# Two layers of attention and routed experts on one core: a longer ring for fetched results, a later end for the experts, a new order at the start of layer 1

## The chip, the core and the metric

The kernel runs on one core of a Trainium2 chip. Its engines are TensorE (PE, matrix products; PEld are its weight loads), VectorE (DVE), ScalarE (ACT), GpSimd (POOL) and SyncE (SP), which issues most of the DMAs. Each runs its own list of instructions in order and waits for others by semaphores. The metric is the time of one execution on the device in microseconds.

## What is computed

Two layers, each an attention and a routed feed-forward side by side on the normalised input, 4096 tokens of 256 channels, all results added to the input:

```python
x = L0_attn_x                                  # (2, 2048, 256)
xn = _layernorm(x)
x = x + _L0_attn_ref(xn, ...) + _L0_ffn_ref(xn, ...)
xn = _layernorm(x)
x = x + _L1_attn_ref(xn, ...) + _L1_ffn_ref(xn, ...)
```

Attention has 16 heads and a causal mask in both layers. Layer 1's has a second, linear attention part, computed in the kernel's last stage. Layer 0's feed-forward has 4 experts with a norm inside each, takes the two best experts of each token and normalises the weighted sum:

```python
top2_w, top2_idx = jax.lax.top_k(g, 2)
top2_out = jnp.take_along_axis(expert_out, idx, axis=-2)
out = jnp.sum(top2_out * top2_w[..., None], axis=-2)
return layer_norm(out, on_g, on_b)
```

Layer 1's has 8 experts, of which each token takes two, and a shared one that all tokens pass; its weighted sum is added to the shared result without a norm.

## The kernel before

It has five stages: a preparation, layer 0, a middle stage (projection, sum and norm between the layers, and layer 1's queries and keys), layer 1 and a final stage. Both layers are built by `stage_layer`. Between stages all engines meet.

A layer is attention and experts interleaved by a planner, the class `Plan`. It is given lanes of steps (`attention_lanes`, `maximum_lanes`, `route_lanes`, `expert_lanes0` or `expert_lanes1`, `combine_lanes0` or `combine_lanes1`), each with a cost, the steps that it needs and the engine. `arrange` plays them through and writes down one order for each engine; the engines then work through that order, whatever the real times are. Experts may take at most a share of TensorE: `LATEST` says at which share of attention's work the experts are to be through.

Attention goes over 8 units (4 heads of one batch entry). A unit has four rows g = 0 to 3 of 512 queries, and row g has 4(g + 1) steps over 128 keys each, so 40 steps a unit. A step is four score products (one a head), an exponential of each on ScalarE (`layer_probs`), for the last four steps of a row a causal mask on GpSimd (`causal`, the AFFINE_SELECT on `layer_probs`), and a value step of products into `layer_sums`. Names as (7,2,8) are unit, row and step. At the end of a row VectorE takes the sums (`sums_out`), TensorE turns them, VectorE divides (`turn_out`) and SyncE stores y. Ahead of the scores the `peaks` products and their maxima on VectorE (`layer_max`, `layer_peaks`) give each query its shift.

The experts work on slots. VectorE chooses and numbers (`choose`, `route`: top two, coefficients at line 1427, slot numbers). SyncE loads rows (`row`), GpSimd scatters each to two slots (`scatter`, DMA_INDIRECT into xs, ring of four), SyncE loads each slot's weights (`fetch`) and rows, TensorE multiplies, and results are stored to ys.

Then the combine chain runs, a tile of 128 tokens at a time, 32 tiles. GpSimd fetches each token's two results back (`gather`, two DMA_INDIRECT a tile into `pair_y`), VectorE weighs and adds them (`mix`, lines 1513 and 1514 in layer 0, 1505 and 1506 in layer 1). In layer 0 it takes the moments (`out_stats`), GpSimd the root (`out_rstd`, `layer_orstd`), VectorE normalises (`out_norm`, lines 1528 and 1529) and SyncE stores. In layer 1 `ff_x` holds the shared result, loaded by SyncE ahead of the mix and stored behind it. `pair_y` and `ff_x` have two buffers, and the moments and the root of layer 0 one:

```python
if t >= 2:
    pool_e.wait_ge(mixed, t - 1)
```

At the start of layer 1 SyncE loads unit 0's queries and keys, the first token group `XT`, the rest of unit 0, the second group, then unit 1 (24 loads), then the values of unit 0 (`staged`, which GpSimd copies into V with a pause for a column of ones), and then the first four rows. GpSimd sets up constants meanwhile, among them two rows of ones in KZ0 and KZ1 (lines 1283 and 1299).

## Time and profile before

| | us |
|---|---|
| median of 3 runs | 2921.47 (2918.95 to 2923.04) |
| the profiled execution | 2919.8, its span 2918.1 |
| TensorE busy | 2570.7 (88%) |
| VectorE busy | 2300.2 (79%) |
| ScalarE busy | 1576.3 (54%) |
| GpSimd busy | 678.6 (23%) |
| layer 0's attention and experts | about 203 to 1390 |
| layer 1's | about 1587 to 2740 |

The page names the engines' shares over the whole span; those are means over stages with different limits. The windows give the same for any stretch, with the granted TensorE clock (PEclk, as a share of full speed) and the DMA share. The timeline shows single instructions with the idle time ahead of each and what ended it, in brackets.

### The profile page before, as it was taken

How to read it: one execution, taken by the hardware profiler on the slowest of the kernel's cores; microseconds unless marked ns; L12 is line 12 of the kernel's file. 1: busy time of each engine (PE TensorE's matmuls, PEld its weight loads, DVE VectorE, ACT ScalarE, POOL GpSimd, SP SyncE). 2: the span in 40 equal slices, each digit the busy share in tenths (PEclk: the TensorE clock that was granted, in tenths of full speed). 3: DMA queues.
4: the chain of work that ended last, by engine and by line, in shares of the span. 5: the costliest groups of instructions: out<-in, count | busy, mean ns of one | idle time of the engine just before them, and what ended most of it. 6: DMA issues, size and time to landing. Idle time of an engine off the chain costs nothing. (4 is left out here: it accounts for less than half of the span.)

```text
span 2918.1 us, 50432 instructions
## 1 busy us (share of the span) xinstructions
PE 2570.7 (88%) x16541; PEld 1272.2 (44%) x16658; DVE 2300.2 (79%) x5728; ACT 1576.3 (54%) x3344; POOL 678.6 (23%) x862
## 2 busy tenths in 40 slices
PE   3548999999999999985575799999999999998699
PEld 2422454544444444421453233444454544552387
DVE  4868888888888887875487898888888888886466
ACT  1424666666766667764233145556666666666311
POOL 3247010101010101264212450000101010106554
PEclk8869999999999999998798699999999999999899
DMA  7574454534343333122696731220335352514664
GB/s 252 201 228 150 130 180 138 161 122 142 95 134 98 113 105 116 62 85 71 205 285 205 215 127 34 59 70 34 86 100 133 100 137 84 141 42 151 186 186 131
DMA packets 408909, 386.30 MB, mean 132 GB/s; under 512 B 108754, under 2 KB 362355, under 8 KB 407635
## 3 DMA queue, kind: packets, MB, share of 16 engines
q1 hardware_dynamic: 395490, 347.62, 39.4%
q0 software_dynamic: 13168, 35.55, 3.9%
q8 instruction: 132, 2.16, 0.3%
q14 instruction: 119, 0.97, 0.1%
HBM read 245.93 MB, written 137.12 MB: 131 GB/s over the span
## 5 line engine op out<-in xcount | busy, mean ns | idle before, releaser
L1357 ACT ACTIVATE layer_probs<-layer_score 128x512 f32<-128x512 f32 (+3 forms) x2560 | 1260.4, 534 | 795.5 <-PE layer_score L1583 674.7
L1436 DVE TENSOR_REDUCE layer_peaks<-layer_max 128x1 f32<-128x512 f32 x1536 | 974.6, 682 | 116.1 <-PE layer_max L1616 101.5
L1583 PE MATMUL layer_score<-layer_QT,layer_KZ 98*128 98x512 bf16 (+7 forms) x2485 | 796.8, 352 | 56.1 <-ACT layer_probs L1357 40.9
L1616 PE MATMUL layer_max<-layer_KZ,layer_QT 128*128 128x512 bf16 (+6 forms) x2518 | 763.1, 354 | 62.4 <-DMA layer_KZ<-kp 21.8
L1600 PE MATMUL layer_sums<-layer_probs,layer_V 128*32 128x512 f32 (+3 forms) x5120 | 574.2, 544 | 19.9 <-POOL layer_probs L1315 19.2
L1439 DVE CUSTOM_DVE_ANT_0 layer_max<-layer_max,layer_reach 128x128 f32<-128x128 f32 (+3 forms) x1024 | 483.4, 512 | 105.5 <-PE layer_max L1616 95.7
L1583 PEld LDWEIGHTS layer_score<-layer_QT,layer_KZ 128*128 128x128 bf16 (+1 forms) x2560 | 227.0, 97 | 522.8 <-ACT layer_probs L1357 348.6
L1315 POOL TENSOR_SCALAR_AFFINE_SELECT layer_probs<-layer_probs 128x512 f32<-128x512 f32 x256 | 164.4, 644 | 1132.9 <-ACT layer_probs L1357 1132.2
L1616 PEld LDWEIGHTS layer_max<-layer_KZ,layer_QT 128*128 128x128 bf16 (+1 forms) x2560 | 242.5, 98 | 415.7 <-DVE layer_peaks L1436 102.4
L1600 PEld LDWEIGHTS layer_sums<-layer_probs,layer_V 128*32 128x32 f32 x5120 | 118.7, 109 | 255.3 <-issue 188.1
L1685 PE MATMUL layer_work<-layer_w,layer_hT 128*128 128x256 f32 x536 | 158.6, 382 | 0.7 <-DVE layer_hn L1495 0.6
L1320 POOL TENSOR_TENSOR layer_hrstd<-layer_hve,layer_half 128x1 f32<-128x1 f32 x67 | 36.3, 541 | 507.6 <-DVE layer_hve L1489 507.5
L1338 POOL DMA_INDIRECT layer_pair_y<-ys,layer_slot_of x128 | 124.6, 973 | 102.0 <-DVE layer_acc L1514 46.5
L1439 DVE DVE_READ_ACCUMULATOR2_ANT layer_peaks<- 128x1 f32 x1024 | 142.4, 139 | 0.4
L1328 POOL DMA_INDIRECT xs<-layer_row_x,layer_slot_of x128 | 123.9, 968 | 66.2 <-DMA layer_row_x<-xn 33.4
L1667 PE MATMUL layer_work<-layer_w,layer_XT 128*128 128x512 f32 x268 | 137.5, 595 | 0.0
L2227 DVE TENSOR_TENSOR final_at<-final_prod_b,final_causal 128x1024 f32<-128x1024 f32 x64 | 75.4, 1219 | 50.6 <-PE final_prod_b L2310 50.6
L1685 PEld LDWEIGHTS layer_work<-layer_w,layer_hT 128*128 128x128 f32 x536 | 97.5, 190 | 30.5 <-issue 1.5
L1369 ACT ACTIVATE layer_hT<-layer_work,layer_ln 128x128 f32<-128x128 f32 x268 | 101.2, 466 | 6.4 <-PE layer_work L1677 4.4
L2275 ACT COPY final_yT<-final_out_b 128x256 f32<-128x256 f32 x32 | 11.9, 372 | 137.7 <-PE final_out_b L2348 137.7
L452 PE MATMUL prep_pT<-ident,prep_xn 128*128 128x128 f32 x64 | 15.7, 426 | 59.0 <-ACT prep_KT L426 37.5
L1470 DVE COPY layer_sumsT<-layer_sums 128x512 f32<-128x512 f32 x64 | 43.9, 686 | 20.0 <-PE layer_sums L1600 19.6
(282 smaller groups left out, 2766.5 us busy)
## 6 DMA issues: line engine op xcount, KB each, us to landing
layer_w<-in_L_ffn_w SPq DMA_DIRECT2D x134, 512.0 KB, 4.2
xs<-zeros SPq DMA_DIRECT2D x36, 256.0 KB, 3.8
layer_QT<-qp SPq DMA_DIRECT2D x48, 192.0 KB, 5.1
layer_KZ<-kp SPq DMA_DIRECT2D x48, 192.0 KB, 5.2
layer_eg<-in_L_ffn_experts_gate SPq DMA_DIRECT2D x72, 128.0 KB, 2.2
layer_eu<-in_L_ffn_experts_up SPq DMA_DIRECT2D x72, 128.0 KB, 2.3
layer_ed<-in_L_ffn_experts_down SPq DMA_DIRECT2D x72, 128.0 KB, 2.2
layer_slot_x<-xs SPq DMA_DIRECT2D x18, 512.0 KB, 4.7
```

What stands on the lines that cost most here:

```text
L1315: nc.gpsimd.affine_select(out=edge, in_=edge, compare_op=ALU.is_ge, fill=0.0, base=0, pattern=[[0, 4], [1, P]], channel_multiplier=-1).the ...
L1328: nc.gpsimd.indirect_dma_start(d[f"xs{layer}"], at, row_x[ring][:], None).then_inc(scattered[ring], 16)
L1338: nc.gpsimd.indirect_dma_start(pair_y[t % 2][:, j, :], None, d[f"ys{layer}"], at).then_inc(gathered[t % 2], 16)
L1357: nc.scalar.activation(probs[:, m // 4 % QUADS, j, q0:TOK], score_b[m % SCORE_BANKS][:, q0:TOK], ACT.Exp)\
L1369: last = nc.scalar.activation(hT[n % 2][:, k], src[:, k * P:(k + 1) * P], ACT.Relu, bias=gain[:, 1, k:k + 1], scale=gain[:, 0, k:k + 1])
L1436: nc.vector.tensor_reduce(peaks[:, 4 * t + j, ch:ch + 1], max_b[k % MAX_BANKS][:], AX_X, ALU.max)\
L1439: nc.vector.tensor_tensor_reduce(max_b[k % MAX_BANKS][:, 0:w], max_b[k % MAX_BANKS][:, 0:w], reach[:, TOK - w:TOK], 1.0, MASKED, ALU.add, ...
L1583: nc.tensor.matmul(dst[:, q0:TOK], keys, queries, start=True, stop=True).then_inc(score_full, 1)
L1600: last = nc.tensor.matmul(sums_b[SLOT * j:SLOT * (j + 1), q0:TOK], V[u % 2][:, kt, SLOT * j:SLOT * (j + 1)], probs[:, q % QUADS, j, q0:TOK ...
L1616: nc.tensor.matmul(dst[:, 0:w], queries, keys, start=True, stop=True).then_inc(peak_full, 1)
L1667: last = nc.tensor.matmul(bank(("norm", n))[:], XT[n % 2][:, k], w1[n % WEIGHT_RING][:, k, :], start=k == 0, stop=k == KC - 1)
L1685: last = nc.tensor.matmul(bank(("slot taken", n))[:, 0:C], hT[n % 2][:, k], w2[n % WEIGHT_RING][:, k, :], start=k == 0, stop=k == PARTS - 1)
```

## The change

It has four edits.

- The ring of fetched results goes from two to four buffers in both layers, in layer 1 that of `ff_x` too (the new ones lie in expert weights that are no longer needed then, so their loads also wait for the last slot to be stored). Moments and root of layer 0 get two sets.
- `LATEST` goes from 0.86 to 0.9 in layer 0 and from 0.9 to 0.93 in layer 1.
- At the start of layer 1 SyncE loads unit 0's values ahead of the first token group, and the first four rows ahead of unit 1.
- The ones of KZ1 are copied by ScalarE from KZ0, behind its first exponential, and no longer set by GpSimd.

The diff's core; what is left out renames `t % 2` to `t % PAIR_RING` in the same way on VectorE and SyncE:

```diff
-LATEST = {0: 0.86, 1: 0.9}
+LATEST = {0: 0.9, 1: 0.93}
 ROWS_RING = 4
+PAIR_RING = 4
 SLOT_RING = 4
...
-        put("sp", "pair", ("pair", (1, part)), 2.5 if turns == 1 else 6.0, [], ("pair", 1, part), lands=12.0)
+        put("sp", "pair", ("pair", (1, part)), 2.5 if turns == 1 else 6.0, [] if turns == 1 else [("row", ROWS_RING - 1)],
+            ("pair", 1, part), lands=12.0)
...
-        put("pool", "gather", ("gather", (t,)), 2.6, [("slot stored", S.S0 - 1)] + done("mixed", t - 2), ("gathered", t), lands=2.5)
+        put("pool", "gather", ("gather", (t,)), 2.6, [("slot stored", S.S0 - 1)] + done("mixed", t - PAIR_RING), ("gathered", t), lands=2.5)
         put("dve", "mix", ("mix", (t,)), 0.9, [("gathered", t)] + done("normed", t - GT), ("mixed", t))
-        put("dve", "out_stats", ("out_stats", (t,)), 0.85, [("mixed", t)] + done("normed", t - 1), ("varied", t))
+        put("dve", "out_stats", ("out_stats", (t,)), 0.85, [("mixed", t)] + done("normed", t - 2), ("varied", t))
         put("pool", "out_rstd", ("out_rstd", (t,)), 0.6, [("varied", t)], ("out_rstd", t))
...
-        put("sp", "ff", ("ff", (t,)), 0.6, [("stored_ff", S.G - 1)] + done("stored_mix", t - 2), ("ff", t), lands=2.5)
-        put("pool", "gather", ("gather", (t,)), 2.6, [("slot stored", S.G * S.KC + slots // GT - 1, 1)] + done("mixed", t - 2),
+        put("sp", "ff", ("ff", (t,)), 0.6, [("stored_ff", S.G - 1), ("slot stored", S.G * S.KC + slots // GT - 1, 1)] + done("stored_mix", t - PAIR_RING),
+            ("ff", t), lands=2.5)
+        put("pool", "gather", ("gather", (t,)), 2.6, [("slot stored", S.G * S.KC + slots // GT - 1, 1)] + done("mixed", t - PAIR_RING),
...
-        pair_y = [sb(f"pair_y{n}", [P, 2, C]) for n in range(2)]
+        pair_y = [sb(f"pair_y{n}", [P, 2, C])[:] for n in range(PAIR_RING if stack else 2)]
...
+            omv, ove, orstd = ([sb(f"{name}{n}", [P, w]) for n in range(2)]
+                               for name, w in (("omv", 2), ("ove", 1), ("orstd", 1)))
...
+            pair_y += [eg[0][:, 2 * n:2 * (n + 1)].rearrange("p i k f -> p i (k f)") for n in range(2)]
...
+            ff_x = [sb(f"ff_x{n}", [P, C])[:] for n in range(2)] + [eu[0][:, n].rearrange("p k f -> p (k f)") for n in range(2)]
...
             else:
+                load_values(0)
                 load_group(0)
                 load_pair(0, 1)
...
-                elif kind == "values":
+                elif kind == "values" and (stack or args[0]):
                     u, = args
...
+                        for n in range(2):
+                            sp.wait_ge(slot_stored[n], 16 * S.S1 // GT)
+                            apart(sp, tick)
...
-            if not stack:
-                pool_e.wait_ge(reach_set, 2)
-                apart(pool_e, tick)
-                nc.gpsimd.memset(KZ[1][M_ROWS, :, :], 1.0).then_inc(setup, 1)
-                pool_e.wait_ge(setup, 2)
-                apart(pool_e, tick)
...
-                    if t >= 2:
-                        pool_e.wait_ge(mixed, t - 1)
+                    if t >= PAIR_RING:
+                        pool_e.wait_ge(mixed, t - PAIR_RING + 1)
...
+            if not stack:
+                act.wait_ge(setup, 1)
+                nc.scalar.copy(KZ[1][M_ROWS, :, :], KZ[0][M_ROWS, :, :]).then_inc(setup, 1)
```

How it moves instructions, at three places. TensorE around the last expert product of layer 0 (`layer_w_0` by `layer_hT`); `layer_max` are maxima, `layer_score` scores, `layer_sums` value steps, `layer_sumsT` the turn at the end of a row. Before:

```order
L1583 MATMUL layer_score<-layer_QT,layer_KZ 128x512
L1616 MATMUL layer_max<-layer_KZ,layer_QT 128x512
L1685 MATMUL layer_work<-layer_w_0,layer_hT 128x256
L1583 MATMUL layer_score<-layer_QT,layer_KZ 128x512
L1616 MATMUL layer_max<-layer_KZ,layer_QT 128x256
L1583 MATMUL layer_score<-layer_QT,layer_KZ 128x512
L1616 MATMUL layer_max<-layer_KZ,layer_QT 128x256
L1600 MATMUL layer_sums<-layer_probs,layer_V 32x512 x8
L1583 MATMUL layer_score<-layer_QT,layer_KZ 128x512 x2
```

and now:

```order
L1591 MATMUL layer_score<-layer_QT,layer_KZ 128x384
L1608 MATMUL layer_sums<-layer_probs,layer_V 32x128 x4
L1591 MATMUL layer_score<-layer_QT,layer_KZ 128x384
L1693 MATMUL layer_work<-layer_w_0,layer_hT 128x256
L1591 MATMUL layer_score<-layer_QT,layer_KZ 128x384
L1645 MATMUL layer_work<-ident,layer_sumsT 128x128 x4
L1591 MATMUL layer_score<-layer_QT,layer_KZ 128x256
L1608 MATMUL layer_sums<-layer_probs,layer_V 32x512 x4
L1591 MATMUL layer_score<-layer_QT,layer_KZ 128x256 x2
L1608 MATMUL layer_sums<-layer_probs,layer_V 32x384 x4
L1591 MATMUL layer_score<-layer_QT,layer_KZ 128x256
L1591 MATMUL layer_score<-layer_QT,layer_KZ 128x128 x4
```

What moved: before, maxima still stand beside scores behind the last expert product, 36 in all, with 196 scores and 51 value steps; now none, with 153 scores and 40 value steps, which are unit 7's. In layer 1 the last expert product had 154 scores, 41 maxima and 40 value steps behind it, and now 109, 2 and 29.

GpSimd at the end of layer 0, whose gathers (`pair_y`), roots (`orstd`) and masks (`probs`) stand in one order. Before:

```order
L1338 DMA layer0_pair_y0<-ys0,layer0_slot_of 128x256 x2
L1315 AFFINE_SELECT layer0_probs<-layer0_probs 128x4x128
L1342 TENSOR_TENSOR layer0_orstd<-layer0_ove,layer0_half 128x1
L1315 AFFINE_SELECT layer0_probs<-layer0_probs 128x4x128 x2
L1338 DMA layer0_pair_y1<-ys0,layer0_slot_of 128x256 x2
L1315 AFFINE_SELECT layer0_probs<-layer0_probs 128x4x128
L1342 TENSOR_TENSOR layer0_orstd<-layer0_ove,layer0_half 128x1
L1338 DMA layer0_pair_y0<-ys0,layer0_slot_of 128x256 x2
L1342 TENSOR_TENSOR layer0_orstd<-layer0_ove,layer0_half 128x1
L1338 DMA layer0_pair_y1<-ys0,layer0_slot_of 128x256 x2
L1342 TENSOR_TENSOR layer0_orstd<-layer0_ove,layer0_half 128x1 x6
```

and now:

```order
L1342 DMA layer0_pair_y2<-ys0,layer0_slot_of 128x256 x2
L1347 TENSOR_TENSOR layer0_orstd0<-layer0_ove0,layer0_half 128x1
L1342 DMA layer0_pair_y3<-ys0,layer0_slot_of 128x256 x2
L1347 TENSOR_TENSOR layer0_orstd1<-layer0_ove1,layer0_half 128x1
L1347 TENSOR_TENSOR layer0_orstd0<-layer0_ove0,layer0_half 128x1
L1347 TENSOR_TENSOR layer0_orstd1<-layer0_ove1,layer0_half 128x1
L1347 TENSOR_TENSOR layer0_orstd0<-layer0_ove0,layer0_half 128x1
L1319 AFFINE_SELECT layer0_probs<-layer0_probs 128x4x128 x2
L1347 TENSOR_TENSOR layer0_orstd1<-layer0_ove1,layer0_half 128x1
L1347 TENSOR_TENSOR layer0_orstd0<-layer0_ove0,layer0_half 128x1
L1319 AFFINE_SELECT layer0_probs<-layer0_probs 128x4x128 x2
L1347 TENSOR_TENSOR layer0_orstd1<-layer0_ove1,layer0_half 128x1
```

What moved: the masks of the last row stood between the last four tiles' gathers, and now stand behind all 32 tiles' gathers and 29 roots. The first mask of row 2 has 20 gathers and 14 roots ahead of it and, since the first gather, 6 masks. In layer 1 the mask (7,2,8) stands behind 11 gathers (16 before) and (7,3,12) behind 31 (29 before).

SyncE at the start of layer 1. Before, the end of unit 1's loads, and what follows them:

```order
L1087 DMA layer1_KZ1<-kp 16x4x1536
L1099 DMA layer1_staged<-xn1 128x16x64
L1160 DMA layer1_row_x0<-xn1 128x256
L1160 DMA layer1_row_x1<-xn1 128x256
L1160 DMA layer1_row_x2<-xn1 128x256
L1160 DMA layer1_row_x3<-xn1 128x256
L1109 DMA layer1_XT0<-xnT1 128x2x512
L1099 DMA layer1_staged<-xn1 128x16x64
```

and now, behind unit 0's first part,

```order
L1093 DMA layer1_KZ0<-kp 16x4x512
L1105 DMA layer1_staged<-xn1 128x16x64
L1115 DMA layer1_XT0<-xnT1 128x2x512
L1091 DMA layer1_QT0<-qp 16x4x1536
L1093 DMA layer1_KZ0<-kp 16x4x1536
```

and behind unit 0's second part:

```order
L1093 DMA layer1_KZ0<-kp 16x4x1536
L1115 DMA layer1_XT1<-xnT1 128x2x512
L1167 DMA layer1_row_x0<-xn1 128x256
L1167 DMA layer1_row_x1<-xn1 128x256
L1167 DMA layer1_row_x2<-xn1 128x256
L1167 DMA layer1_row_x3<-xn1 128x256
L1091 DMA layer1_QT1<-qp 16x4x512
L1093 DMA layer1_KZ1<-kp 16x4x512
```

What moved: the values of unit 0 (`staged`) go ahead of the first token group, from behind 50 loads to behind 12; the four rows go ahead of unit 1's 24 loads. What follows them all, the second values, a group and the weights, stays there.

## Rows read from the trace of the kernel before

**Rows 1.** Windows: length, busy PE PEld DVE ACT POOL, PEclk, DMA share, GB/s

```profile
1222.50:1366.00 143.50, 113.37 (x637) 29.31 (x644) 95.65 (x246) 93.44 (x194) 86.72 (x105) 0.93 0.27 82
...
2400.00:2600.00 200.00, 198.20 (x1393) 101.56 (x1392) 167.55 (x427) 130.76 (x266) 13.67 (x21) 1.00 0.34 96
...
2628.40:2740.60 112.20, 89.51 (x527) 25.11 (x523) 60.85 (x132) 72.50 (x149) 71.64 (x78) 0.95 0.51 152
```

**Rows 2.** Timeline, both layers' ends: start, us, engine, line, what [idle <-releaser]

```profile
1365.64 0.32 SPq L1131 DMA_DIRECT2D y<-layer_y  x1
...
1389.69 0.48 DVE L1529 SCALAR_TENSOR_TENSOR layer_fo<-layer_fo,layer_orstd,ong 128x256 f32<-128x256 f32 x1
...
1395.17 2.02 SPq L1805 DMA_DIRECT2D mid_yg<-y  x4
...
2738.36 0.32 SPq L1131 DMA_DIRECT2D y<-layer_y  x1
...
2740.31 0.32 SPq L1211 DMA_DIRECT2D ff<-layer_ff_x  x1
```

**Rows 3.** Timeline of GpSimd, combine chain of layer 0

```profile
1222.56 1.03 POOL L1338 DMA_INDIRECT layer_pair_y<-ys,layer_slot_of  x1 [11.23 <-DMA ys<-layer_slot_y]
...
1304.79 0.99 POOL L1338 DMA_INDIRECT layer_pair_y<-ys,layer_slot_of  x1 [2.30 <-DVE layer_acc L1514]
...
1373.07 0.96 POOL L1338 DMA_INDIRECT layer_pair_y<-ys,layer_slot_of  x1 [0.30 <-issue]
...
1374.04 0.59 POOL L1342 TENSOR_TENSOR layer_orstd<-layer_ove,layer_half 128x1 f32<-128x1 f32 x1
```

**Rows 4.** Windows of the moved work; then the maxima left behind each

```profile
1220.40:1251.70 31.30, 27.95 (x145) 7.04 (x145) 26.16 (x68) 20.78 (x45) 22.14 (x27) 0.89 0.31 89
...
2625.40:2655.60 30.20, 27.50 (x164) 8.53 (x162) 28.14 (x61) 19.91 (x46) 20.40 (x23) 1.00 0.45 137
...
L1616 PE MATMUL layer_max<-layer_KZ,layer_QT x11: 379/379/389, 1252.3 to 1272.8; 128*128 128x512 bf16 x11
...
L1616 PE MATMUL layer_max<-layer_KZ,layer_QT x6: 377/381/389, 2656.0 to 2662.9; 96*128 96x512 bf16 x6
```

**Rows 5.** Timeline of GpSimd, masks (7,2,8) and (7,2,10) with (7,2,11)

```profile
1307.62 0.63 POOL L1315 TENSOR_SCALAR_AFFINE_SELECT layer_probs<-layer_probs 128x512 f32<-128x512 f32 x1
...
1313.72 1.42 POOL L1315 TENSOR_SCALAR_AFFINE_SELECT layer_probs<-layer_probs 128x512 f32<-128x512 f32 x2
```

**Rows 6.** Timeline of GpSimd, tail of layer 1

```profile
2628.42 1.00 POOL L1338 DMA_INDIRECT layer_pair_y<-ys,layer_slot_of  x1 [1.42 <-DMA ys<-layer_slot_y]
...
2688.98 0.85 POOL L1315 TENSOR_SCALAR_AFFINE_SELECT layer_probs<-layer_probs 128x512 f32<-128x512 f32 x1
...
2726.07 0.63 POOL L1315 TENSOR_SCALAR_AFFINE_SELECT layer_probs<-layer_probs 128x512 f32<-128x512 f32 x1 [1.78 <-ACT layer_probs L1357]
```

**Rows 7.** Timelines, a window and SyncE waits at the start of layer 1

```profile
1600.84 6.92 POOL L1299 MEMSET layer_KZ<- 2x8192 bf16 x1 [0.15 <-POOL layer_reach L1294]
...
1601.32 6.58 DVE L1427 TENSOR_SCALAR layer_coef<-layer_slot_x 128x256 f32<-128x256 f32 x1
...
1602.00:1607.00 5.00, 3.16 (x6) 1.01 (x5) 5.00 (x1) 1.19 (x2) 5.00 (x1) 0.89 1.04 225
...
1628.54 1.04 POOL L1308 COPY layer_V<-layer_staged 128x1024 f32<-128x1024 f32 x1 [20.78 <-DMA layer_staged<-xn]
...
1652.37 0.98 POOL L1328 DMA_INDIRECT xs<-layer_row_x,layer_slot_of  x1 [11.51 <-DMA layer_row_x<-xn]
...
SPq L101 <- POOL layer_V L1308: 1.9, 1, 1.9
...
1655.44 1.94 PE L1600 MATMUL layer_sums<-layer_probs,layer_V 128*32 128x512 f32 x8 [5.36 <-POOL layer_probs L1315]
```

**Rows 8.** Gathers of layer 0 (ns min/median/max); landing of all gathers (us)

```profile
L1338 POOL DMA_INDIRECT layer_pair_y<-ys,layer_slot_of x64: 942/962/1212, 1222.6 to 1373.1; - x64
...
DMA to landing us min/median/max: 2.7/2.8/3.9
```

50 lines of the change are left out of this document (25 added, 25 removed).

## The prediction

> **What bounds the kernel now.** I read the windows by stage first, then the timelines of the two places where a layer ends and of the one where layer 1 begins. Well inside a layer TensorE is the bound: 198.2 of 200 us are busy [rows 1]. Once the experts are done only attention and the fetching back of routed results are left, and no engine is full: TensorE 113 of 143.5 us and GpSimd 87 in layer 0, 90 and 72 of 112.2 in layer 1 [rows 1]. There two chains run side by side, and the stage ends with the later one.
>
> In layer 0 attention is over at 1365.64, when its last result is stored, but the combine chain (gather, mix, moments, root, norm) goes on to 1389.69 + 0.48 = 1390.2, and the next stage issues its first load at 1395.17 [rows 2]. So 24.5 us belong to the combine chain alone. In layer 1 the two end together: last y store at 2738.36, last combined store at 2740.31 [rows 2].
>
> Why the chain is slow: a new gather waits 2.30 us for the mix of two tiles before [rows 3], and a root is queued behind that gather while VectorE waits for the root. 32 tiles fill 1390.2 - 1222.6 = 167.6 us [rows 2, 3], 5.24 a tile. GpSimd's own work a tile is less: 0.96 + 0.30 + 0.95 us for two gathers with the gap between them, a root of 0.59 and a gap of 0.16, which is 2.97 us; without a root 2.52 [rows 3].
>
> **Part 1, four buffers and two sets of moments.** With four buffers a gather waits for a mix four tiles back, and in the new order each root stands behind a gather whose mix is long done. GpSimd then runs without a pause, at 2.97 us a tile in layer 0 and 2.52 in layer 1. VectorE has two mixes, two norms, each some 0.48 us [rows 2], and three shorter moment steps a tile, nearly as much, so 2.97 is a floor that VectorE may raise. As the combine was 24.5 us late in layer 0, that is what there is to win from this part alone. No instruction is added to the chain.
>
> **Part 2, experts end later.** By the order, the last expert product of layer 0 now stands behind 43 more scores, 36 more maxima and 11 more value steps. Attention then keeps one whole unit (8 units in all) without experts. In the trace these 43 scores took 31.3 us, with 27.95 us of TensorE busy, and 11 of the maxima came after [rows 4]. At some 0.22 us each these add 2.4 us: at most 30.4 us of work; busy time in a loose stretch is overstated, so I take 28.5 us (26 to 30.5). So the experts end 28.5 us later, and attention, whose last unit begins at once behind them, ends 31.3 - 28.5 = 2.8 us earlier. In layer 1 it is 45 scores, 39 maxima and 11 value steps: 30.2 us, 27.5 busy, 6 maxima left [rows 4], again 28.5 us, and attention gains 1.7.
>
> The price is that every gather starts 28.5 us later and that GpSimd has to do in the attention of one unit what it had longer for. It also masks attention's diagonal blocks (causal), in order, between the gathers.
>
> **Layer 0, summed.** First gather 1222.56 + 28.5 = 1251.1. Before the mask of the block (7,2,8) the new order has 20 gathers, 14 roots and 6 masks: 20 x 2.52 + 14 x 0.45 (a root takes the place of part of a gap) + 6 x 0.6 = 60.3, so 1311.4. Attention would want it at 1307.62 - 2.8 = 1304.8 [rows 5]: it waits. Masks, two gathers and two roots later the fourth mask of that row is done at about 1320.8, where it was done at 1313.72 + 1.42 = 1315.1 [rows 5]. That is 5.7 us late, and attention has 12 full steps after it in which GpSimd (10 gathers, 13 roots, three of them with no gather beside them: 31.5 us, to 1352.3) is ahead again. So attention ends at 1365.64 + 5.7 = 1371.4, with the last norm just before it. Stage end 1390.2 to 1371.4: **-19 us**. If GpSimd were never late, attention alone would set 1362.8, -27.5; with 0.15 us more a tile, -14.
>
> **Layer 1, summed.** First gather 2628.42 + 28.5 = 2656.9 [rows 6]. Eleven gathers, then the first mask of row 2: 2656.9 + 27.7 = 2684.6. Four gathers stand between that mask and the fourth, done at 2698.0; it was done at 2688.98 + 0.85 = 2689.8 [rows 6]. Attention is 8 us late. Sixteen more gathers, 40.3 us, stand ahead of the first mask of the last row: 2697.9 + 40 = 2737.9, where it was 2726.07 [rows 6]. Then the last gather pair (2.5) and three more masks, the last of which waits for exponentials behind the first value step: about 2743.1, and 3.6 us more to the last y, as now (masks end 2734.8, store 2738.36). The last store goes out at 2746.7 and not at 2740.31 [rows 2]: **+6.3 us**. Bounds: 0 if the moved work is only some 24 us and attention does not wait twice, +10 at 0.1 us more a gather. Here the two edits work against each other: 64 gathers of 1.26 us need 80.6 us, and after the experts attention has 82 us left.
>
> **Layer 1, start.** SyncE's queue has the values ahead of the first group, four rows ahead of unit 1's 24 loads. One 6.92 us memset goes from GpSimd to a copy on ScalarE, which is idle there. In the trace VectorE's conversion of the gate to coefficients takes 6.58 us, exactly inside that memset [rows 7]; without it some 0.4. But the two gate steps behind it wait for a tanh of the first group's products, and that group's load now comes 0.5 MB later in a stretch where the DMA engines are full (share 1.04, 225 GB/s) [rows 7]: some 2 us late. So VectorE's routing starts 0 to 2 us earlier, not 6.
>
> The Trainium skill has both sides of this, in SBUF — State Buffer, Who interferes with whom: a VectorE tensor_scalar may take a port pair that GpSimd also uses, one engine waits for the other's whole instruction, and ScalarE has ports of its own. By that rule the trace agrees: 6.58 us beside a memset of 6.92. By the rule alone the start would be worth 6 us; the sum does not take that.
>
> GpSimd waits 20.78 us for the values before its first scatter, at 1628.54; SyncE in turn waits 1.9 us for GpSimd's copy of them [rows 7]. Both go. What is late next is row 4, behind the expert weights in SyncE's queue: GpSimd waits 11.51 us for it, to 1652.37, and a value step on TensorE 5.36 us behind that, to 1655.44 [rows 7]. SyncE does the same transfers as before ahead of row 4, so it gains its 1.9 us and little more, and the scatters now share the full DMA engines earlier. **-2 us**; bounds +2 (the 1 MB of earlier scatters displaces the weights) and -6 (the stall of 5.36 goes).
>
> **Sum.** -19 + 6.3 - 2 = -14.7 us. The profiled execution took 2919.8 us (span 2918.1) and the median of the runs shown is 2921.47, 1.7 above it. So 2905.1 on the profile's scale and **2906.8 us** for the median.
>
> **Rivals.**
> - *GpSimd is never late for attention* (less moved work, masks at the right moments). Layer 0 gains 27.5. In layer 1 the 32 pairs and 8 masks alone end at 2656.9 + 84.7, and with 3.8 us for the last landing and mix at 2745.4: +5. With the start -24.5: 2897. For it: GpSimd idles for 40% of both tails now. Against it: by the count above it is behind in row 2 already.
> - *The pace a tile hardly falls* (slower side). If buffers are not what holds the chain but the hand-over between GpSimd and VectorE, the later end of the experts is paid in full. With a pace p in layer 1, masks included, and p + 0.6 in layer 0, the stages end at 2656.9 + 32p + 3.8 (the last landing, 2.8 [rows 8], and mix) and at 1251.1 + 32(p + 0.6) + 5 (with moments and norm too), and all told the change is 64p - 196.5 us. My forecast is p near 2.7; it turns at **3.07**. Layer 1's pace is now (2740.3 - 3.8 - 2628.4) / 32 = 3.38, which gives +20: 2941. For it: VectorE's work is nearly GpSimd's in layer 0, and a gather took up to 1.212 us, median 0.962 [rows 8], while both engines worked. Against it: the waits named in the trace are for a mix two back, and that dependency is gone.
> - The Trainium skill (the same page, A bandwidth-pool intuition that's wrong) has a rule that would bring about this rival: a DMA prepared on GpSimd that takes 620 ns alone took 3100 beside a VectorE copy. What it would do here is lengthen each gather as VectorE's mixes move closer. The trace does not agree so far: none of 64 gathers exceeds 1.212 us [rows 8].
> - *The gain and the loss cancel*: GpSimd at 3.15 us a tile in layer 0 and 2.75 in layer 1. Then -12 and +12, the start -2: 2919, within 0.2%.
>
> **Chances.** Forecast 0.53, with a range of its own from 2896 to 2916; GpSimd never late 0.22; cancelling 0.12; slower 0.10; the rest 0.03. The predicted time is the likeliest case's. The range, 2892 to 2919.5, takes in the first two, with their bounds, and the edge of the third. Faster by over 0.2% (5.8 us, about what a measurement can tell here) 0.80; same 0.11; slower 0.09.
>
> **What would show it.** In the changed profile: gathers of layer 0 without a wait for a mix, some 3 us a pair with its root; the last layer-0 store near 1371 and the next stage's loads near 1376; the masks of rows 2 and 3 starting right behind a gather, with TensorE waiting for them. In layer 1 first gather near 2656 less what was won before, and 90 us from there to the stage's end. The coefficient step at the start of layer 1 at 0.4 us; the first scatter at about 1621; row 4 two us earlier. It is wrong if TensorE's work in the middle of the layers changes, which I cost at nothing as the same products fill the same 99%: each per cent there would be 20 us.

## The result and the profile after

The changed kernel takes 2905.98 us (median of 6 runs, 2903.19 to 2911.01), the one before 2920.22 (6 runs, 2918.95 to 2923.04): a ratio of 0.9947, interval 0.9937 to 0.9957. That is 14.2 us less; forecast were 14.7. The profiled execution has a span of 2901.5, which is 16.6 less than that of the kernel before. The forecast time was right to a microsecond, but the profiles and the experiments show that the terms behind it were not.

Windows of the changed kernel, for the ends of both layers and the middle of layer 1 (length, busy time of PE, PEld, DVE, ACT and POOL with instructions, granted PE clock, DMA share, GB/s), beside [rows 1]:

```profile
1252.90:1381.00 128.10, 89.99 (x469) 22.76 (x469) 86.83 (x236) 72.58 (x151) 96.38 (x110) 0.84 0.37 104
2384.00:2584.00 200.00, 198.41 (x1392) 99.12 (x1385) 164.24 (x404) 131.83 (x267) 14.30 (x22) 1.00 0.36 105
2633.30:2727.00 93.70, 68.36 (x351) 16.75 (x343) 37.03 (x74) 51.61 (x105) 68.80 (x72) 0.83 0.64 184
```

The middle is as full as before. TensorE's granted clock at the ends is lower on average than it was, 0.84 and 0.83 after 0.93 and 0.95 (1.00 is its level of 2.4 GHz, 0.50 that of 1.2 GHz). In layer 0 its value steps now wait longer for GpSimd's masks: 9.2 us in all, where in the kernel before they waited 5.2 (1222 to 1366). The changed kernel's waits from 1252 to 1381 (us in total, times, longest):

```profile
PE layer_sums L1608 <- POOL layer_probs L1319: 9.2, 6, 5.5
```

SyncE's timeline at both ends (start, us, line, what), beside [rows 2]:

```profile
1377.38 0.32 SPq L1138 DMA_DIRECT2D y<-layer_y  x1
1381.13 0.37 SPq L1813 DMA_DIRECT2D mid_yg<-y  x1
...
2722.60 0.32 SPq L1221 DMA_DIRECT2D ff<-layer_eu  x1
2724.67 0.32 SPq L1138 DMA_DIRECT2D y<-layer_y  x1
2726.97 0.32 SPq L2162 DMA_DIRECT2D final_k_in<-kal  x1
```

Layer 0 gives the middle stage its first load at 1381.13 and not at 1395.17: 14.0 us. From there to the final stage's first load it is 1345.8 us; before, 2743.18 - 1395.17 = 1348.0: another 2.2. But these 2.2 are not layer 1's. Its own first load goes out here, first in the kernel before and then in the changed one:

```profile
1587.42 0.70 SPq L1085 DMA_DIRECT2D layer_QT<-qp  x1
```

```profile
1570.56 0.70 SPq L1091 DMA_DIRECT2D layer_QT<-qp  x1
```

So the middle stage, which no edit touches, took 192.3 us and then 189.4, and layer 1, from this load to the final stage's first, took 1155.8 and then 1156.4. Over the thirteen kernels profiled for this text the middle stage took from 187.1 to 193.0 us.

The start has its new shape. Timeline: the two steps of [rows 7], the first scatter, and SyncE's load of the third token group, which comes before the weights:

```profile
1585.17 0.29 DVE L1435 TENSOR_SCALAR layer_coef<-layer_slot_x 128x256 f32<-128x256 f32 x1
...
1605.41 1.10 POOL L1332 DMA_INDIRECT xs<-layer_row_x,layer_slot_of  x1 [20.55 <-DVE layer_r_coef L926]
...
1606.98 8.61 SPq L1115 DMA_DIRECT2D layer_XT<-xnT  x1
...
1637.73 0.98 POOL L1332 DMA_INDIRECT xs<-layer_row_x,layer_slot_of  x1 [18.54 <-DMA layer_row_x<-xn]
...
1640.79 1.94 PE L1608 MATMUL layer_sums<-layer_probs,layer_V 128*32 128x512 f32 x8 [6.97 <-POOL layer_probs L1319]
```

The coefficient step takes 0.29 us and not 6.58. But SyncE now stands 8.61 us at the load of the third group (before, its four rows at 1620.88 took 6.35 us together), and GpSimd waits 18.54 us for row 4 where it waited 11.51. The first value step comes 259.7 us behind the middle stage's first load, where it came after 260.3; counted from layer 1's own first load it is later, 70.2 us after 68.0.

GpSimd in layer 0, the first gather, a filled stretch and the mask (7,2,8), beside [rows 3] and [rows 5]:

```profile
1252.92 1.03 POOL L1342 DMA_INDIRECT layer_pair_y<-ys,layer_slot_of  x1 [0.95 <-DMA ys<-layer_slot_y]
...
1304.73 1.25 POOL L1342 DMA_INDIRECT layer_pair_y<-ys,layer_slot_of  x1 [0.17 <-issue]
1306.29 1.16 POOL L1342 DMA_INDIRECT layer_pair_y<-ys,layer_slot_of  x1 [0.30 <-issue]
1307.47 0.58 POOL L1347 TENSOR_TENSOR layer_orstd<-layer_ove,layer_half 128x1 f32<-128x1 f32 x1
1308.23 1.21 POOL L1342 DMA_INDIRECT layer_pair_y<-ys,layer_slot_of  x1 [0.18 <-issue]
...
1318.36 0.64 POOL L1319 TENSOR_SCALAR_AFFINE_SELECT layer_probs<-layer_probs 128x512 f32<-128x512 f32 x1
```

Of the waits of a gather for a mix (26 in the kernel before, 46.5 us), two are left:

```profile
POOL layer_pair_y L1342 <- DVE layer_acc L1522: 2.3, 2, 1.6
```

Elsewhere between its first and its last gather GpSimd pauses for little but the gaps ahead of its gathers. A tile takes 3.50 us here (1304.73 to 1308.23) and not 2.97, because the two gathers take 1.25 and 1.16 us. In layer 1 (beside [rows 6]) the first gather, the first mask of row 2 and the first of row 3:

```profile
2633.31 1.00 POOL L1342 DMA_INDIRECT layer_pair_y<-ys,layer_slot_of  x1 [5.30 <-DMA ys<-layer_slot_y]
...
2661.26 0.81 POOL L1319 TENSOR_SCALAR_AFFINE_SELECT layer_probs<-layer_probs 128x512 f32<-128x512 f32 x1
...
2715.41 0.80 POOL L1319 TENSOR_SCALAR_AFFINE_SELECT layer_probs<-layer_probs 128x512 f32<-128x512 f32 x1
```

### The profile page after: what moved, and what is told of

Read it like the earlier page. It is cut to its first block and busy times, and to the rows that moved or that the text cites. A ratio compares the mean times of both kernels' runs of the same rounds, so it can differ in the third digit from the quotient of the medians.

```text
span 2901.5 us, 50430 instructions
## 1 busy us (share of the span) xinstructions
PE 2575.3 (89%) x16540; PEld 1275.2 (44%) x16658; DVE 2289.4 (79%) x5728; ACT 1583.7 (55%) x3345; POOL 677.8 (23%) x861
## 5 line engine op out<-in xcount | busy, mean ns | idle before, releaser
L1624 PE MATMUL layer_max<-layer_KZ,layer_QT 128*128 128x512 bf16 (+5 forms) x2513 | 756.1, 353 | 62.0 <-DMA layer_KZ<-kp 21.8
L1608 PE MATMUL layer_sums<-layer_probs,layer_V 128*32 128x512 f32 (+3 forms) x5120 | 581.3, 550 | 27.3 <-POOL layer_probs L1319 26.0
L1342 POOL DMA_INDIRECT layer_pair_y<-ys,layer_slot_of x96 | 99.4, 1036 | 33.0 <-issue 24.5
```

Of the source, the lines that this page charges most:

```text
L1342: nc.gpsimd.indirect_dma_start(pair_y[t % PAIR_RING][:, j, :], None, d[f"ys{layer}"], at)\
L1608: last = nc.tensor.matmul(sums_b[SLOT * j:SLOT * (j + 1), q0:TOK], V[u % 2][:, kt, SLOT * j:SLOT * (j + 1)], probs[:, q % QUADS, j, q0:TOK ...
L1624: nc.tensor.matmul(dst[:, 0:w], queries, keys, start=True, stop=True).then_inc(peak_full, 1)
```

## The experiments

One table for all, from the profiled executions, in us. "First stretch" runs up to the middle stage's first load, "second" from there to the final stage's first load. "y" is the last store of attention, "c" the last store of the combine chain, in the second stretch counted from the middle stage's first load. "Layer 1 alone" leaves the middle stage out: it runs from layer 1's first load to the final stage's. The ratio is to the runs of the kernel before in the same comparison.

| kernel | median | ratio (95%) | layer 0: y | c | first | layer 1: y | c | second | layer 1 alone |
|---|---|---|---|---|---|---|---|---|---|
| before | 2920.22 | 1 | 1365.6 | 1390.3 | 1395.2 | 1343.2 | 1345.1 | 1348.0 | 1155.8 |
| the change | 2905.98 | 0.9947 (0.9937 to 0.9957) | 1377.4 | 1376.4 | 1381.1 | 1343.5 | 1341.5 | 1345.8 | 1156.4 |
| e1 four buffers only | 2927.89 | 1.0021 (1.0012 to 1.0030) | 1381.8 | 1357.2 | 1384.5 | 1359.5 | 1322.4 | 1362.7 | 1171.6 |
| e2 experts later only | 2922.30 | 1.0005 (0.9995 to 1.0016) | 1365.8 | 1376.7 | 1381.6 | 1331.8 | 1361.5 | 1363.8 | 1170.8 |
| e3 start only | 2920.46 | 0.9998 (0.9989 to 1.0007) | 1366.0 | 1390.6 | 1395.5 | 1343.6 | 1345.7 | 1348.5 | 1159.2 |
| e4 root one place earlier | 2888.76 | 0.9892 (0.9875 to 0.9908) | 1365.6 | 1359.4 | 1368.1 | 1338.8 | 1341.5 | 1343.7 | 1155.4 |
| e5 e1 with masks in time | 2887.26 | 0.9886 (0.9870 to 0.9902) | 1361.9 | 1348.9 | 1365.0 | 1339.5 | 1336.0 | 1342.7 | 1153.7 |
| e6 the change with masks in time | 2906.95 | 0.9954 (0.9940 to 0.9968) | 1364.1 | 1374.9 | 1379.8 | 1331.0 | 1350.5 | 1353.5 | 1160.8 |
| e7 ones by ScalarE only | 2921.34 | 1.0004 (0.9994 to 1.0013) | 1366.1 | 1390.7 | 1395.6 | 1342.9 | 1344.9 | 1347.7 | 1158.7 |
| e8 e2 with the root five back | 2994.09 | 1.0255 (1.0240 to 1.0271) | 1355.2 | 1446.9 | 1451.8 | 1328.5 | 1358.7 | 1361.2 | 1174.1 |
| e9 e5, layer 1's experts at 0.92 | 2894.17 | 0.9903 (0.9888 to 0.9919) | 1364.8 | 1351.6 | 1368.0 | 1342.9 | 1347.5 | 1350.6 | 1161.7 |
| e10 e5, layer 1's experts at 0.91 | 2878.53 | 0.9852 (0.9837 to 0.9867) | 1364.2 | 1351.0 | 1367.4 | 1334.3 | 1333.3 | 1336.8 | 1148.1 |
| e11 e1 with GpSimd's order of e5 in layer 0 | 2937.76 | 1.0063 (1.0047 to 1.0080) | 1393.6 | 1371.8 | 1396.7 | 1359.1 | 1320.5 | 1362.2 | 1174.4 |

Some of these kernels run the same planned orders in a stretch, which shows how far one profiled execution can be trusted. The first stretch of e5, e9 and e10 has the same orders and takes 1365.0 to 1368.0 us; layer 1 of e1 and e11 differs by 2.8 us and that of e2 and e8 by 3.3. A difference of 3 us in one stretch is therefore not yet an effect.

### e1 to e3: each part alone

e1 is the change without these two edits and the start's:

```diff
-LATEST = {0: 0.9, 1: 0.93}
+LATEST = {0: 0.86, 1: 0.9}
```

> The kernel before with the four buffers and the two sets of moments alone; experts end where they ended, the start of layer 1 is as it was. If the two chains explain the result (theory): the first gather of layer 0 stays at 1222.6 and 32 pairs at 3.45 us, the pace seen in the changed kernel, are done by some 1340, so attention alone ends layer 0, with its last store at 1365.6 as before and the next stage's first load at about 1371, 24 us earlier. In layer 1 attention's last store stays at 2738 less those 24, and the combine no longer ends behind it: 2 us more. All told -26, about 2894 us, which is less than the whole change. Rival: the later end of the experts is what made room, and gathers that run closer to VectorE's mixes hold attention's masks up here as well; then layer 0 gains 14 as in the changed kernel or less, and the time is 2906 or more.

e2 is the kernel before with the opposite edit of that line and nothing else.

> The kernel before with two buffers and one set of moments, in which only the experts end later (the numbers 0.86 and 0.9 become 0.9 and 0.93). If a tile costs the hand-over of 5.24 us in layer 0 and 3.38 in layer 1 wherever the experts end, every gather is 28.5 us later in layer 0 and 22 to 28 in layer 1 and both stages end as much later: 2920 + 50 to 57, about 2973. Rival: attention's masks and VectorE's attention steps are what stretch the hand-over, so it shortens once less of attention is left: then layer 0 loses only 15 and layer 1 some 10, about 2945. Second question, the middle of layer 1: its 160th score came 6 us earlier from the stage's start in the changed kernel (218 for 224 us). If that is the order in which experts get their share, it is 218 here too; if it is the new start of the stage, it stays 224.

e3 has the change's four edits of the start of layer 1 alone.

> The kernel before with only the start of layer 1 changed: values ahead of the first group in the queue, unit 1's loads behind row 3, the ones of the second key buffer copied by ScalarE. If the start costs what the changed profile shows at its first value step (69.5 us after the stage's first load, before 67.3), and nothing more, the time is 2922, +2, and the 160th score is 226 us after the stage's first load. Rival: the earlier scatters and the 6.6 us of VectorE are kept and the 160th score comes at 218 as in the changed kernel: then the time is 2914 to 2916.

None of the parts alone makes the kernel faster, and one makes it slower. The times expected for e1 (2894) and for e2 (2973, or 2945 by its rival) were missed; of e1 the rival came true, 2906 or more. In layer 0 four buffers alone win 10.7 us and the later experts alone 13.6; together they win 14.0, so the two gains do not add. In the second stretch each alone loses, 14.7 and 15.8 us, and together they win 2.2; in layer 1 alone it is 15.8 and 15.0 lost, and together 0.6. The columns y and c say why. With four buffers alone the combine is through 23 us sooner there (1322.4 for 1345.1) and attention 16 us later. With later experts alone attention is through 11 us sooner and the combine 16 us later. Only with both edits together do the two chains again end some 2 us apart, as they did before.

The second surprise is e2 in layer 0. With two buffers, the tiles of the second half, which took 5.16 us each, take 3.4, only because the experts end later. GpSimd's waits, first of the kernel before (1222 to 1366), then of e2 (1251 to 1366):

```profile
POOL layer_pair_y L1338 <- DVE layer_acc L1514: 40.2, 24, 2.3
```

```profile
POOL layer_pair_y L1338 <- issue: 14.8, 60, 0.3
POOL layer_orstd L1342 <- DVE layer_ove L1522: 1.4, 1, 1.4
POOL layer_pair_y L1338 <- DVE layer_acc L1514: 1.1, 3, 0.4
```

40.2 us of waiting for a buffer became 1.1 with the same two buffers, so the number of buffers alone does not explain the 40.2.

e3 settles the start: it leaves the kernel's time where it was. (In its profile layer 1 takes 3.4 us more and the middle stage 3.0 less.) On e2's question, the 160th score of layer 1 came early there too (134.2 us behind the 16th, in the change 133.5, before 142.2), so that came with the experts' number.

### e4 and e8: where the root stands

Reading GpSimd's and VectorE's orders side by side shows a loop. In the second half of layer 0's tiles in the kernel before, with gather and root on GpSimd and mix and norm on VectorE:

```
GpSimd   gather 22, root 17, gather 23, root 18, gather 24, root 19
VectorE  norm 16, mix 20, stats 17, norm 17, mix 21, stats 18, norm 18, mix 22
```

Gather 23 waits for mix 21 (two buffers). Mix 21 stands behind norm 17, norm 17 waits for root 17, and root 17 stands behind gather 22. So each tile runs gather, root, norm and mix one after the other. In e2 the root stands one place nearer, root 15 right behind gather 19, and nothing closes: gather 20 waits for mix 18, which VectorE has ahead of norm 15. More buffers open the loop as well: in e1 the combine chain of layer 0 is through at 1357.2 and not at 1390.3. e4 is the kernel before with one more need in the planner:

```diff
-        put("pool", "gather", ("gather", (t,)), 2.6, [("slot stored", S.S0 - 1)] + done("mixed", t - 2), ("gathered", t), lands=2.5)
+        put("pool", "gather", ("gather", (t,)), 2.6, [("slot stored", S.S0 - 1)] + done("mixed", t - 2) + done("out_rstd", t - 5), ("gathered", t), lands=2.5)
```

> The kernel before, with two buffers and the experts ending where they did; only the planner of layer 0 places gather t behind root t-5, so that root t stands ahead of gather t+5 and not behind it. Theory (a loop through the queues, not the number of buffers): VectorE has mix t+4 behind norm t, norm t waits for root t, root t stands behind gather t+5, and gather t+6 waits for mix t+4; with the root one place earlier the loop is open. Then the second half of layer 0's tiles takes 3.4 to 3.9 us each and not 5.5, and the last gather starts at about 1345 (before 1373.1). The masks of the last two rows then stand behind 23 and 32 gathers, which holds attention to 1370 or 1375; the next stage's first load is at about 1380 and the time about 2906. Rival (the two buffers are the bound): still 5 us or more a tile, last gather after 1365, time 2920. Layer 1 is as before in both.

e8 does the opposite to the kernel of e2:

```diff
-        put("pool", "out_rstd", ("out_rstd", (t,)), 0.6, [("varied", t)], ("out_rstd", t))
+        put("pool", "out_rstd", ("out_rstd", (t,)), 0.6, [("varied", t)] + ([("gathered", t + 5)] if t + 5 < S.TILES else []), ("out_rstd", t))
```

> The kernel of e2 (two buffers, experts later) with the planner of layer 0 placing root t behind gather t+5 throughout, where it stood behind gather t+2 to t+4. Theory (the loop through the queues closes when the root stands five gathers back and there are two buffers): 5.2 to 5.5 us a tile where e2 took 3.5; last gather of layer 0 at about 1416 (1359.6), next stage's first load at about 1438 (1381.6), and 2975 to 2980 all told. Rival (in the kernel before it was VectorE's maxima among the mixes that made the tiles slow, and e4 won by other moves): hardly slower than e2, last gather before 1375, 2922 to 2935.

Both paces came out as the loop has it; the times did not. e4 was expected at 2906, with attention held to 1370 or 1375 by masks behind more gathers, and attention was not held; e8 was expected at 2975 to 2980 and takes 2994.09. e4, with two buffers and the experts where they were, takes 2888.76 us, 32 less than before and 17 less than the change. Its gathers from 1301 on, GpSimd's timeline:

```profile
1301.00 0.57 POOL L1342 TENSOR_TENSOR layer_orstd<-layer_ove,layer_half 128x1 f32<-128x1 f32 x1
1301.75 1.22 POOL L1338 DMA_INDIRECT layer_pair_y<-ys,layer_slot_of  x1 [0.17 <-issue]
1303.27 0.95 POOL L1338 DMA_INDIRECT layer_pair_y<-ys,layer_slot_of  x1 [0.30 <-issue]
1304.24 0.59 POOL L1342 TENSOR_TENSOR layer_orstd<-layer_ove,layer_half 128x1 f32<-128x1 f32 x1
1305.00 1.22 POOL L1338 DMA_INDIRECT layer_pair_y<-ys,layer_slot_of  x1 [0.17 <-issue]
```

and those of e8:

```profile
1381.96 0.99 POOL L1338 DMA_INDIRECT layer_pair_y<-ys,layer_slot_of  x1 [2.30 <-DVE layer_acc L1514]
1383.26 0.95 POOL L1338 DMA_INDIRECT layer_pair_y<-ys,layer_slot_of  x1 [0.30 <-issue]
1384.22 0.59 POOL L1342 TENSOR_TENSOR layer_orstd<-layer_ove,layer_half 128x1 f32<-128x1 f32 x1
1387.12 0.99 POOL L1338 DMA_INDIRECT layer_pair_y<-ys,layer_slot_of  x1 [2.31 <-DVE layer_acc L1514]
```

3.25 us a tile against 5.16, and the wait of 2.30 us in front of each gather is the one of [rows 3]. e4's store c comes 31 us sooner, with attention's last store where it was, and its first stretch is 27.1 us shorter. Its second is 4.3 us shorter with unchanged orders; 3.9 of that lie in the middle stage, which the edit does not touch. A planner's edit moves more than one step, which is why the times cannot be read as the loop's alone (in e4 the mask (7,2,8) now stands behind 23 gathers and not 20), but the pace, opened by one edit and closed by the other, is the loop's. By the same count it would close at seven places back with four buffers; that was not tried. The change has the root six back, and its tiles run at 3.5 us.

### e5, e6 and e11: masks behind gathers

e1 lost where attention's masks stand behind more gathers: (7,2,8) behind 28 in layer 0 and 26 in layer 1, where the kernel before has 20 and 16. e5 is e1 with a table that makes gather t wait, in the planner only, for a mask:

```diff
+BEHIND = {0: {6: 276, 7: 277, 8: 278, 9: 280, 10: 281, 11: 283, 15: 288, 16: 289, 17: 291, 24: 300, 25: 301, 26: 303}, 1: {2: 282, 6: 288, 7: 289, 8: 291, 19: 300, 20: 301, 21: 303, 31: 316}}
...
+    behind = lambda t: [("causal", BEHIND[0][t])] if t in BEHIND[0] else []
...
-... + done("mixed", t - PAIR_RING), ("gathered", t), lands=2.5)
+... + done("mixed", t - PAIR_RING) + behind(t), ("gathered", t), lands=2.5)
```

> The kernel of e1 (four buffers and two sets of moments, nothing else), with the planner told how many gathers may stand ahead of attention's masks: in layer 0 24 ahead of the first mask of row 2 of the last unit and not 28, in layer 1 6 ahead of row 1 (was 11), 19 ahead of row 2 (was 26), 31 ahead of row 3 (was 32). Theory (the masks behind too many gathers are what e1 lost): attention's last store in layer 0 returns from 1381.8 to 1366 to 1370, and in layer 1 from 1167.7 after the stage's first load to some 1150; all told 2897. Rival (VectorE's mixes and norms ahead of attention's sums, or gathers that are slower beside them, hold attention): attention stays within 5 us of e1 in both layers and the time is 2920 to 2928.

Attention's last stores return to 1361.9 and 1339.5, 20 us sooner than in e1 in each layer, and the kernel takes 2887.26: without later experts and without the new start it is 19 us faster than the change. TensorE's clock differs too. Windows over the end of layer 0, of e1 and then of e5:

```profile
1223.00:1382.00 159.00, 124.28 (x636) 31.52 (x644) 108.69 (x287) 93.34 (x194) 99.25 (x116) 0.86 0.28 83
```

```profile
1223.00:1362.00 139.00, 110.60 (x637) 29.52 (x644) 106.83 (x287) 93.59 (x194) 97.01 (x116) 0.99 0.33 95
```

And within them, again of e1 and then of e5, 1323 to 1343:

```profile
1323.00:1343.00 20.00, 15.56 (x71) 4.08 (x76) 13.39 (x36) 8.70 (x20) 14.86 (x18) 0.57 0.38 106
```

```profile
1323.00:1343.00 20.00, 15.86 (x92) 3.27 (x86) 13.07 (x41) 14.42 (x27) 12.98 (x15) 1.00 0.38 112
```

In these 20 us TensorE is as busy in both, but gets 71 products done at a granted clock of 0.57, mostly the lower level, and 92 at 1.00. e1's TensorE stood 1.7 us for the mask of 1324.8, its clock was 0.99 from 1320 to 1325 and 0.50 from 1325 to 1340. The waits for masks themselves are small in e1 (3.8 us in 4 times over the whole end of the layer; 0.6 in e5) beside the 20 us that attention ends later. How much of the rest is the lower clock, and what lowered it, was not tried.

e6 gives the change such a table, with 16 and 28 gathers ahead of rows 2 and 3 in layer 0, and 8 and 22 in layer 1.

> The changed kernel, with the planner told how many gathers may stand ahead of attention's masks: in layer 0 16 ahead of the first mask of row 2 of the last unit (was 20) and 28 ahead of row 3 (was 32), in layer 1 8 (was 11) and 22 (was 31). Theory (the masks behind too many gathers): attention's last store in layer 0 comes at 1368 to 1372 (1377.4), in layer 1 at about 1142 after the stage's first load (1153.4), with the combine's end then level with it at about 1148; 5 us less in layer 0 and 6 in layer 1, 2895 all told. Rival (GpSimd is full in these stretches, so what the masks gain the gathers lose): the combine ends as much later, and the time stays at 2904 to 2908.

The rival won: attention's last store comes 13 us sooner in both layers, the combine 1.5 us sooner in layer 0 and 9 us later in layer 1, and the time is that of the change. With later experts GpSimd has no slack there (it is 96.38 us busy of 128.1 in the change, and more is lost in the gaps of 0.17 and 0.30 us ahead of its gathers), and each mask ahead of a gather delays the combine.

e11 asks whether the masks alone did it in e5. Layer 0 of e1 keeps its order on all engines but GpSimd, which takes e5's.

```diff
-    plan = Plan(S, layer, turns)
+    ahead = Plan(S, layer, turns)
+    kept, BEHIND[layer] = BEHIND[layer], {}
+    plain = Plan(S, layer, turns)
+    BEHIND[layer] = kept
+    plan = plain
+    plan.pool = ahead.pool if layer == 0 else plain.pool
```

> The kernel of e1 with one queue of one layer changed: GpSimd in layer 0 runs in the order of e5 (24 gathers ahead of the first mask of row 2, masks of the earlier rows spread among fewer gathers), while VectorE, TensorE, ScalarE and SyncE keep the order of e1. Layer 1 is that of e1. Theory (the masks alone held attention in e1): attention's last store of layer 0 is at 1362 to 1368 and not at 1381.8, the next stage's first load at about 1368, and the time 2911, 16 less than e1. Rival (in e5 it was VectorE's changed order too that freed attention): the store stays at 1375 or later, 2920 to 2928.

My theory falls. Attention's last store is at 1393.6, later than e1's, and the time, 2937.76, is above the rival's 2920 to 2928 too. What waits now, VectorE and then TensorE, 1223 to 1384:

```profile
DVE layer_acc L1530 <- DMA layer_pair_y<-ys,layer_slot_of: 21.5, 9, 4.2
```

```profile
PE layer_work L1654 <- DVE layer_sumsT L1487: 13.7, 3, 10.5
```

VectorE still has its mixes where e1 has them, ahead of attention's sums. They wait for gathers that now come later, and TensorE waits up to 10.5 us for the sums behind them. So the masks can't be moved on one engine alone: attention is held by whichever queue puts more of the combine ahead of it than is ready, and in e5, where the planner moved both, VectorE waits 1.6 us for its gathers and TensorE 0.8 us for the sums. VectorE's order alone was not tried.

### e7: the ones

> The kernel before with one edit: the ones of the second key buffer of layer 1 are copied by ScalarE and not set by GpSimd. VectorE's coefficient step should take 0.3 to 0.4 us and not 6.58. Theory: that is all, because the step behind it waits for the first group's product, and the first value step waits for row 4 anyway; 2921, no change. Rival: VectorE's routing is done some 6 us earlier and the stage with it; 2915.

No difference that can be measured. VectorE's routing ends 5.8 us sooner (its last coefficients are reduced at 1615.44 + 0.42, before at 1621.19 + 0.42); 2.7 us of that are layer 1's own earlier beginning in this profile, so 3.0 us were won within the layer. But the unit's values are not there. GpSimd's timeline:

```profile
1626.00 1.04 POOL L1302 COPY layer_V<-layer_staged 128x1024 f32<-128x1024 f32 x1 [28.02 <-DMA layer_staged<-xn]
```

It waits 28.02 us for them where it waited 20.78 [rows 7], and gets to the copy 41.3 us behind the layer's first load, where it got there after 41.1.

### e9 and e10: a version that beats both

```diff
-LATEST = {0: 0.86, 1: 0.9}
+LATEST = {0: 0.86, 1: 0.91}
...
-BEHIND = {0: {...}, 1: {2: 282, 6: 288, 7: 289, 8: 291, 19: 300, 20: 301, 21: 303, 31: 316}}
+BEHIND = {0: {...}, 1: {3: 288, 4: 289, 5: 291, 15: 300, 16: 301, 17: 303, 30: 316, 31: 317}}
```

> As e9 with 0.91 and 15 and 30 gathers ahead of the rows. Theory: attention's last store of layer 1 at about 1146 and the last gather at about 1132, 3 us less than e5, 2884. Rival: no difference from e5, 2887.

e9 is the same with 0.92 and 12 and 28 gathers.

> The kernel of e5 with the experts of layer 1 ending later (0.92 for 0.9) and 12 gathers ahead of the first mask of row 2, 28 ahead of row 3. In e2 and e6 the later end (0.93) brought attention's last store of layer 1 from 1150 to 1138 after the stage's first load, and the gathers' start from 1041 to 1061. Theory (two chains that should end together): at 0.92 attention's last store at about 1143 and the last gather at about 1139 where e5 has 1149.8 and 1125; the stage is 5 to 8 us shorter, 2880 all told. Rival (GpSimd is full, gathers stretch between masks as in e6, where the last gather was at 1148): no gain, 2886 to 2890.

e10 was expected 3 us below e5, at 2884, and e9 at 2880 or, by its rival, at 2886 to 2890; e9's 2894.17 is in neither. (The 1125 for e5 in the text of e9 is misread: it counts only the gathers into two of the four buffers. The last of all is at 1142.5, held behind a mask.) e10 takes 2878.53 us, 0.9852 of the kernel before; the last two stores of layer 1, its SyncE:

```profile
2700.66 0.32 SPq L1222 DMA_DIRECT2D ff<-layer_eu  x1
2701.68 0.32 SPq L1139 DMA_DIRECT2D y<-layer_y  x1
2704.16 0.32 SPq L2166 DMA_DIRECT2D final_k_in<-kal  x1
```

Both chains end within 1.0 us of each other, 9 to 12 us earlier than in the kernel before; 3.6 of these lie in the middle stage, and layer 1 alone is 7.7 us shorter. e9 is one step too far: its second stretch is 2.6 us longer than before, and layer 1 alone 5.9. In its row 1 the four gathers ahead of mask (7,1,5) put that mask at 1067.7 us after the end of layer 1's first load, where e10 has it at 1059.8. By what part e9's loss comes from that mask was not tried.

## Why the prediction was right, and where it was not

**What bounds the kernel, and the rule of two chains.** Right: every end in the table is the later of y and c, plus 2.2 to 5 us.

**Layer 0, -19 forecast, -14.0 measured.** The first gather was to be at 1251.1 and is at 1252.9; mask (7,2,8) 1311.4, is 1318.4; last y 1371.4, is 1377.4; next stage 1376, is 1381.1. So the count of what stands ahead of the mask held, and one term was too small: 2.97 us of GpSimd a tile, taken from gathers that had no VectorE beside them, is 3.50 in the filled stretch; one wait for a mix, of 1.59 us, was left too. From the first gather to that mask it was to be 60.3 us and is 65.4, which is 0.26 us more for each of the 20 tiles. The prediction had called 2.97 a floor and put -14 beside "0.15 us more a tile".

**Part 1, four buffers.** Half right. The prediction names nearly every link of the loop (a gather waits for the mix two back, a root is queued behind that gather, VectorE waits for the root), and four buffers do open it: in e1 the combine chain of layer 0 is through 33 us sooner. The step that failed is the price, "As the combine was 24.5 us late in layer 0, that is what there is to win from this part alone". From the buffers alone layer 0 wins 10.7 us, because attention then ends 16 us later, at 1381.8; that loss was priced only for both edits together. And the buffers were not needed: e4 opens the loop without a third one, e8 closes it again, and e2 opened it by accident of the planner. The rival on the hand-over between GpSimd and VectorE had its place right, but took for granted that it could not be opened.

**Part 2, experts end later.** 28.5 us was right in layer 0 (30.4) and too much in layer 1, where the first gather comes at 2633.31 - 1381.13 = 1252.2 us into the second stretch and not at 2628.42 - 1395.17 = 1233.3: 18.9. Of the missing 9.6 us, 2.8 are the middle stage's; most of the others lie between the 16th and the 160th score of the layer. Windows from the 16th to the 160th score, the kernel before, then the change, then e2:

```profile
1670.20:1812.40 142.20, 134.58 (x743) 50.20 (x742) 125.51 (x310) 73.62 (x148) 49.40 (x55) 0.95 0.25 82
```

```profile
1656.00:1789.50 133.50, 127.04 (x730) 48.12 (x730) 122.86 (x307) 73.21 (x147) 48.52 (x55) 1.00 0.27 86
```

```profile
1658.30:1792.50 134.20, 128.11 (x730) 48.79 (x730) 123.12 (x307) 73.18 (x147) 49.15 (x56) 0.99 0.27 87
```

It holds 13 matmuls fewer, and the granted clock is 1.00 and not 0.95. The middle, which the prediction costed at nothing, was thus wrong by 8 to 9 us, at the one place where the layer is not yet full (up to the 16th score the change is 2.7 us longer). The clock seems to go with the order: the four kernels profiled with 0.93 have 0.97 to 1.00 there, the seven with 0.90 have 0.95 or 0.96. But e9, at 0.92, has 0.95, and e10, at 0.91, 0.98. What in the order does it stays open.

**Layer 1, +6.3 forecast, and +4.3 with its start.** It came out at +0.6, 1155.8 to 1156.4. With the shift of the first gather the rest fits. From the first gather to the last y it was to be 89.8 us and is 2724.67 - 2633.31 = 91.4. Mask (7,2,8) comes 27.95 us after the first gather (27.7 forecast) and (7,3,12) 82.1 (81.0). The term that failed is the 28.5 us: from layer 1's own first load the first gather came 21.8 us later (1062.8 after 1041.0). The 0.22 us for each of the maxima left behind is in no row either; [rows 4] have 379 ns for those of 128x512.

**Start, -2 forecast.** Not seen. From layer 1's first load the first value step comes 2.2 us later in the changed kernel (70.2 after 68.0; kernels with the old start have 68.0 to 70.3, so this is no sure loss), and e3 and e7 find no difference in the time. Row 4 is late next, as said. VectorE's routing was to be 0 to 2 us sooner and ends 34.1 us behind the layer's first load, 0.4 later than before; in e7, where the first group's load stays in its place, it ends 3.0 us sooner. That the later load eats what the memset frees was right. What was missed is that SyncE itself stands for 8.61 us at the third group's load, with 24 loads of unit 1 and the second values just ahead of it. Why it stands there is open; the DMA share is 1.09 in that time.

**The rivals.** GpSimd is late for attention in the change, in both layers, so the case of 2897 did not come; e6 shows it would not have come with the masks in time either. The slower case did not come with the whole change; e1 shows it is real for the buffers alone (+6 us), by attention being late and not by a slow chain. (Its formula leaves attention out: at the forecast's own p of 2.7 it gives -24 and not -14.7.)

**The sum.** Between the two profiled executions layer 0 reads -14.0 for -19 and layer 1 with its start +0.6 for +4.3; the middle stage reads -2.8 and the final one -0.4, both forecast at nothing. That makes -16.6 on the profile's scale, and -14.2 between the medians. Layer 0 missed by 5.0 us to one side, the other three by 6.9 together to the other side, and 2.4 more lie between the two scales. That the sum is right to half a microsecond is luck. The experiments, not the sum, tell which steps can be used again.

## What to carry to other kernels

Where engines work through fixed orders, a wait named in a profile ("for a mix two back") may be a loop through two queues, and a missing buffer only one of its links: write the few steps of one round of both queues side by side, and see whether moving one small step a place forward opens it, before paying for more buffers. When two chains share an in-order engine, speeding up one takes time from the other: give the planner the positions that the trace shows, on all the queues that they share, and let both end together. And try each part of a combined change alone; here each was worth nothing or less, and the pair was worth 14 us.
